# Two transformer layers on one core: the first two steps written out, k's stacking rows of units 0 and 1 issued by ScalarE, the second layer's conditioning made in six pieces

**Profile.** How to read it: one execution, slowest core, us unless ns; L and a number is a source line. 1 busy time by engine, 2 the same in 40 slices (tenths; PEclk the granted TensorE clock), 3 DMA queues, 4 the chain that set the end, 5 groups by cost and what they waited for, 6 DMA issues and landing times.

```text
span 840.6 us, 14631 instructions
## 1 busy us (share of the span) xinstructions
PE 704.0 (84%) x5592; PEld 583.4 (69%) x5592; DVE 434.7 (52%) x854; ACT 409.4 (49%) x703; POOL 287.9 (34%) x299
## 2 busy tenths in 40 slices
PE   3769667999999999689895878698989889898977
PEld 3638356988788888577673756577667676766767
DVE  4242354465747465466654647356566665545240
ACT  2212264465555565454463563564636465554622
POOL 4112023153433425334242351733416152322343
PEclk9955595699999999699998999899999999999989
DMA  6348434334444354403132251130313222130100
GB/s 185 87 83 240 116 96 83 81 72 102 89 108 96 84 117 84 110 14 115 22 85 77 98 141 52 49 95 2 102 41 81 61 71 59 32 97 3 43 19 17
DMA packets 110248, 67.45 MB, mean 80 GB/s; under 512 B 41242, under 2 KB 108042, under 8 KB 110180
## 3 DMA queue, kind: packets, MB, share of 16 engines
q1 hardware_dynamic: 109764, 66.27, 31.5%
q10 hardware_dynamic: 416, 0.26, 0.1%
HBM read 30.27 MB, written 7.11 MB: 44 GB/s over the span
## 4 chain that ended last, share of the span: by engine, by line
PE 43%; DVE 19%; ACT 10%; POOL 9%; SPq 8%; issue 8%; DMA 2%; ACTq 1%; POOLq 0%; DVEq 0%
DVE mx L914 8%; PE ps L1352 8%; PE ps L1157 7%; PE ps L1183 4%; PE ps L1334 3%; POOL g_lo L470 3%; SPq L341 3%; PE ps L1247 3%; PE ps L1316 3%; PE ps L1099 3%; SPq L325 3%; PE ps L1286 2%; POOL qk_row L478 2%; PE ps L1239 2%; DVE ss L876 2%
## 5 line engine op out<-in xcount | busy, mean ns | idle before, releaser
L470 POOL TENSOR_TENSOR g_lo<-g_y,g_hi 128x768 fp32r<-128x768 f32 x48 | 87.8, 1841 | 249.4 <-ACT g_hi L651 249.4
L1334 PE MATMUL ps<-hs,w 128*128 128x256 f32 (+1 forms) x1008 | 141.7, 293 | 8.1 <-ACT g_y L646 4.6
L1334 PEld LDWEIGHTS ps<-hs,w 128*128 128x128 f32 (+1 forms) x1008 | 127.1, 192 | 18.9 <-ACT g_y L646 8.3
L627 ACT ACTIVATE prob<-ps 128x1024 f32<-128x1024 f32 x96 | 98.4, 1025 | 69.9 <-PE ps L1278 37.6
L1352 PE MATMUL ps<-w,g_hi 128*128 128x288 f32 x576 | 126.7, 305 | 0.1
L1352 PEld LDWEIGHTS ps<-w,g_hi 128*128 128x128 f32 x576 | 95.4, 192 | 4.7 <-POOL g_lo L470 0.3
L914 DVE TENSOR_REDUCE mx<-ps 128x4 f32<-128x1024 f32 x64 | 78.4, 1225 | 38.2 <-PE ps L1247 38.2
L646 ACT ACTIVATE g_y<-ps 128x256 f32<-128x256 f32 x144 | 54.9, 382 | 86.7 <-PE ps L1334 70.0
L1352 PE MATMUL ps<-w,g_lo 128*128 128x288 f32 x288 | 89.3, 310 | 0.0
L1157 PE MATMUL ps<-wqkv,hs 128*128 128x288 f32 (+1 forms) x448 | 81.7, 331 | 8.1 <-DVE wqkv L788 8.1
L1157 PEld LDWEIGHTS ps<-wqkv,hs 128*128 128x128 f32 (+1 forms) x448 | 69.5, 211 | 16.9 <-issue 11.8
(11 more groups left out here) (132 smaller groups left out, 1165.9 us busy)
## 6 DMA issues: line engine op xcount, KB each, us to landing
stack<-qk_h SPq DMA_DIRECT2D x128, 126.0 KB
stack<-qk_l SPq DMA_DIRECT2D x64, 126.0 KB
w_raw<-in_w SPq DMA_DIRECT2D x6, 576.0 KB, 5.9
w_raw<-in_w SPq DMA_DIRECT2D x6, 432.0 KB, 5.2
xp<-in_x SPq DMA_DIRECT2D x16, 144.0 KB, 3.0
ada_w<-in_ada_w SPq DMA_DIRECT2D x8, 288.0 KB
stack<-qk_h SPq DMA_DIRECT2D x128, 18.0 KB
v_scratch<-qk_row SPq DMA_DIRECT2D x16, 144.0 KB, 2.8
```

The lines of the kernel that those rows point to most:

```text
L470: pool.tensor_tensor(g_lo[:, 3 * j:3 * j + 3, :], g_y[:, (u + j) % 2, :, :], g_hi[:, 3 * j:3 * j + 3, :].bitcast(F32), ALU.subtract).then_ ...
L627: act.activation(prob[:, at:at + 2, :], ps[:, S0:S1 + 1, :], ACT.Exp).then_inc(exp_done, 1)
L1334: ins = pe.matmul(ps[:, (W0, W1)[m % 2], 0:TOK], w1[0:rows, b, m * P:(m + 1) * P], hs[0:rows, 1, a, :], start=(n == 0), stop=(n == len(PAS ...
```

**Old kernel.**

| what | value |
|---|---|
| time, median of 3 runs | 844.38 us (841.57 to 846.53) |
| the profiled execution: its own time | 842.85 us |
| the profiled execution: span | 840.6 us |
| PE busy | 704.0 us (84%) |
| DVE, ACT, POOL busy | 434.7, 409.4, 287.9 us |
| mean granted TensorE clock | 0.916 |
| chain that ended last | PE 43%, DVE 19%, ACT 10%, POOL 9%, SyncE's queue 8%, issue 8% |

**Task.**

```python
# layer 0
ada = silu(c) @ ada_w + ada_b                      # c: 8 x 288, ada_w: 288 x 1728
shift_a, scale_a, gate_a, shift_m, scale_m, gate_m = split(ada, 6)
x = x + gate_a * attention(layernorm(x) * (1 + scale_a) + shift_a)
x = x + gate_m * mlp(layernorm(x) * (1 + scale_m) + shift_m)       # exact gelu
# layer 1: its own weights
mod = silu(c) @ ada_w.T + ada_b
shift_a, scale_a, gate_a, shift_m, scale_m, gate_m = split(mod, 6)
x = x + tanh(gate_a) * attention(rmsnorm(x) * (1 + scale_a) + shift_a)  # q, k rms-normalised per head
x = x + tanh(gate_m) * mlp(rmsnorm(x) * (1 + scale_m) + shift_m)        # tanh gelu
```

**Patch.** Steps -2 and -1 are no longer run through the general step function; each engine has them written out, in an order of its own. x of unit 0 is loaded first. The two layers' conditioning is separated: layer 0's second half goes between the q, k products of unit 1 and the maxima of unit 0, its two gate rows to the end of the written-out part and to step 0. Layer 1's conditioning weights are loaded in six pieces of 288 columns, one at the start of each of steps 0 to 5, into a tile of their own, and each piece is multiplied at the end of that step, into PSUM bank M1. k's rows (6 of the 24 stacking DMAs) of units 0 and 1 are issued by ScalarE. The high and low parts of layer 0's weights of the projection and of the first MLP product are made in step 0, those of the second in step 1. The store of layer 0's gates is still waited for by SyncE ahead of its step 0, that of layer 1's in step 8.

```diff
 # SyncE
+            def load_piece(k):
+                wait(sp, ada_ps, 4 + k if k > 0 else 0)
+                at = k * ADA_KIND if k < 4 else 4 * ADA_KIND + (k - 4) * D
+                sp.dma_start(ada_piece[:, 0:2, :], A["ada_w1"][:, 0:2, at:at + D]).then_inc(piece_in, 16)
...
             def step(n):
...
+                if 0 <= n < 6:
+                    load_piece(n)
+                if n == 6:
+                    store_gates(1)
...
-                if n == -2:
-                    load_ada(1, 0)
-                    load_ada(1, 1)
-                    load_w1(0)
-                    store_gates(0)
-                if n == -1:
-                    sp.wait_ge(ada_ps, 6)
-                    load_w2(0)
-                    store_gates(1)
-                    sp.wait_ge(gates_out, 32)
...
+            load_ada(0)
+            load_wqkv(0)
+            load_ada(1)
+            load_xp(1)
...
+            stack_rows(0, 0)
+            stack_tail(0)
+            load_xp(2)
+            v_to_groups(0)
+            stack_rows(1, 0)
+            stack_tail(1)
+            load_xr(0)
+            load_wproj(0)
+            v_to_groups(1)
+            store_gates(0)
+            sp.wait_ge(gates_out, 16)
+            for n in range(0, NU + 2):
                 step(n)
 # ScalarE
+            modulate(1, 0)
+            stack_rows(0, 1)
...
+            qk_high(1, 0)
+            qk_high(1, 1)
+            stack_rows(1, 1)
 # VectorE
                 for k in range(4):
+                    if n == 0 and k == 3:
+                        gate_row(1)
+                        rest_low(wproj_raw, wproj, 0, D, 2)
+                        rest_low(w1_raw, w1, 0, QKW, 3)
                     if is_unit(X) and layer_of(X) == 0:
                         maxima(X, k)
...
+                if 0 <= n < 6:
+                    piece_out(n)
 # TensorE
+            def condition_piece(k, u):
+                pe.wait_ge(piece_in, 48 * (k + 1))
+                pe.wait_ge(mx_done, n_chunks(u + 1))
+                if k < 4:
+                    ins = kind_product(lambda m, blk: ps[0:m, M1, blk * NB:(blk + 1) * NB], ada_piece, 0)
+                else:
+                    ins = gate_product(ps[0:NB, M1, 0:D], ada_piece, 0)
+                ins.then_inc(ada_ps, 1)
...
                 chunk(3)
+                if n == 0:
+                    condition_gate(1)
                 down(3)
...
-                if n == -2:
-                    condition(0, 1)
-                if n == -1:
-                    condition(1, 0)
-                    condition(1, 1)
+                if 0 <= n < 6:
+                    condition_piece(n, X)
...
+            condition(0)
+            transpose_z(0, 0)
...
+            for i in range(5):
+                qk_block(0, i)
+            transpose_z(1, 0)
...
+            for i in range(4):
+                qk_block(1, i)
+            condition(1)
+            for k in range(4):
+                max_scores(0, k)
...
+            transpose_max(0)
+            condition_gate(0)
+            for n in range(0, NU + 2):
                 step(n)
```

More of the change, by code:

```diff
@@ L185, in build @@
         set_up, b2_chain, fill_in, zero_in = sem("set_up"), sem("b2_chain"), sem("fill_in"), [sem("zero_in0"), sem("zero_in1")]
-        ada_in = [[sem(f"ada_in{l}{p}") for p in range(2)] for l in range(2)]
+        ada_in, piece_in = [sem("ada_in0"), sem("ada_in1")], sem("piece_in")
         ada_ps, mod_set, rows_set, tanh_done, gates_out = (
@@ L225, in _, with load_ada @@
         def _(sp):
-            def load_ada(layer, part):
-                to, w, b, done = ada_w[layer], A[f"ada_w{layer}"], A[f"ada_b{layer}"], ada_in[layer][part]
+            def load_ada(part):
+                to, w, b, done = ada_w0, A["ada_w0"], A["ada_b0"], ada_in[part]
                 kinds = slice(2 * part, 2 * part + 2)
@@ L301, in store_gates @@
                 wait(sp, tanh_done, layer)
-                sp.dma_start(gates_dram[layer].rearrange("b g d -> b (g d)"), ada_rows[layer]).then_inc(gates_out, 16)
+                sp.dma_start(gates_dram[layer], ada_rows[layer]).then_inc(gates_out, 16)
             def stack_rows(u, side):
@@ L330, in stack_tail @@
                 sp.wait_ge(qkl_done, 3 * u + 3)
-                for side in range(2):
+                for side in sides:
                     for half in range(2):
@@ L362, in v_to_groups @@
                              v_dram[par].rearrange("(j g) (h d) -> h j g d", j=8, h=H)).then_inc(v_in[par], 16)
[L364 to L379, removed]
             def step(n):
@@ L408, in step @@
                     stack_tail(R)
-                if is_unit(S):
+                if n == 0:
+                    load_w2(0)
+                if is_unit(S) and S > 0:
                     load_xr(S)
@@ L418, in step @@
                     load_w1(1)
-                if n == -2:
-                    load_ada(1, 0)
-                    load_ada(1, 1)
-                    load_w1(0)
-                    store_gates(0)
-                if n == -1:
-                    sp.wait_ge(ada_ps, 6)
-                    load_w2(0)
-                    store_gates(1)
-                    sp.wait_ge(gates_out, 32)
-            for n in range(-2, NU + 2):
+            for half in range(NT):
+                sp.dma_start(xp[:, half, :], A["x"][0, P * half:P * half + P, :].rearrange("(j r) d -> r j d", r=H)).then_inc(xp_in, 16)
+            sp.dma_start(c_t[:, :, :], A["c_t"]).then_inc(c_in, 16)
+            for tile, name in ((ident, "ident"), (mask_w, "mask_w"), (gains, "gains"), (apart, "apart")):
+                sp.dma_start(tile[...], A[name]).then_inc(const_in, 16)
+            load_ada(0)
+            load_wqkv(0)
+            load_ada(1)
+            load_xp(1)
+            for layer in range(2):
+                sp.dma_start(b2_raw[:, layer * D:(layer + 1) * D], A[f"b2{layer}"][0:2, :]).then_inc(bias_in, 16)
+            sp.wait_ge(set_up, 3)
+            for half in range(2):
+                for side in range(2):
+                    sp.dma_start(stack[64 * half + KDATA:64 * half + KMAX, 0, side, :].rearrange("p (h t) -> p h t", t=P).bitcast(F32),
+                                 apart_r[:, side, :].unsqueeze(1).to_broadcast([8, H, P]).bitcast(F32)).then_inc(fill_in, 16)
+                sp.dma_start(stack[64 * half + KMAX:64 * half + KSUM, 0, 1, :].rearrange("p (h t) -> p h t", t=P).bitcast(F32),
+                             ones_r[0:1, :].unsqueeze(1).to_broadcast([1, H, P]).bitcast(F32)).then_inc(fill_in, 16)
+            stack_rows(0, 0)
[10 more added lines that the diff above has]
+            for n in range(0, NU + 2):
                 step(n)
@@ L517, in step @@
                     h_lo(O, 1)
+                if n == 1:
+                    for c in range(3):
+                        w2_low(0, c)
                 if is_unit(O):
@@ L541, in _ @@
             pool.memset(v_sb[:, :, :, DH:DH + 1].rearrange("p a t e -> p (a t) e"), 1.0).then_inc(set_up, 1)
+            norm_scale(0, 0)
             blocks_low(wqkv_raw, wqkv, 0, wq_hi, wq_lo)
-            for n in range(-2, NU + 2):
+            h_lo(0, 0)
+            norm_scale(1, 0)
+            h_lo(1, 0)
+            for n in range(0, NU + 2):
                 step(n)
@@ L547, in _, with load_w1, stack_rows, rest_high @@
         def _(act):
+            def load_w1(layer):
+                for blk, slot in ((0, 3), (1, 4), (2, 2)):
+                    act.dma_start(w1_raw[:, slot, :], A[f"w1{layer}"][:, blk, :]).then_inc(w1_in, 16)
+            def stack_rows(u, side):
+                if u > 0:
+                    act.wait_ge(ordq_done, 2 * u)
+                    act.wait_ge(ordk_done, 2 * u)
+                act.wait_ge(qkh_done, 3 * u + 1 + side)
+                act.wait_ge(qkl_done, 3 * u + 1 + side)
+                for half in range(2):
+                    for part, tile in enumerate((qk_h, qk_l, qk_h)):
+                        to = stack[64 * half + DH * part:64 * half + DH * part + DH, 0, side, 0:14 * P]
+                        src = tile[0:BLK, 2 * TOK * side:2 * TOK * (side + 1)].rearrange("r (a f t) -> r a f t", a=2, f=2)[:, :, half, :]
+                        act.dma_start(to.rearrange("d (h a t) -> d h a t", h=7, a=2).bitcast(F32),
+                                      src.bitcast(F32)).then_inc(stacked(u)[0], 16)
+            def rest_high(raw, c, end, tmp):
+                wait(act, wr_done, tmp)
+                act.activation(sq[0:KREM, 0:end - c].bitcast(F32R), raw[0:KREM, 2, c:end], ACT.Copy).then_inc(wt_done, 1)
             def blocks_high(raw, w, layer, w_in, dmas, hi, tmp, width):
@@ L757, in step @@
                             squares(R, i // 3)
+                    if n == 0 and i == turn:
+                        act.wait_ge(b2_chain, 2)
+                        blocks_high(wproj_raw, wproj, 0, wp_in, WP_DMAS, wp_hi, 2, D)
+                        blocks_high(w1_raw, w1, 0, w1_in, W_DMAS, w1_hi, 3, F)
+                    if n == 1 and i == 4:
```

(119 more changed lines are left out.)

110 lines of the change are left out of this document (39 added, 71 removed).

**Forecast.** The prediction took TensorE to bound the kernel from about 160 us on, behind a serial start. A start 40 us shorter, minus 13 us for the pieces, gave about 27 us: 817 us, range 802 to 833 us.

**Outcome.** Faster: a run takes 1.2% less time than it did.

| what | before | after |
|---|---|---|
| time, median of 5 runs each | 843.01 us (840.67 to 846.53) | 833.22 us (829.59 to 835.34) |
| ratio to before, 95% interval | | 0.9878 (0.9838 to 0.9917) |
| the profiled execution: its own time, span | 842.85, 840.6 us | 829.59, 827.3 us |

The kernel became 9.8 us faster; the five runs of before are the three behind the 844.38 us above and two more. The profiled execution of after is the shortest of its five (the spans of the others are 829.8 to 832.5 us), so a difference of 3 us between two traces says little by itself.

The account below looks back on a forecast made before the run.

Parts of the forecast that it names:

- TensorE bounds the kernel behind the start: From about 160 us on, TensorE was taken as the bound: 38.05 us busy in a stretch of 40 us at full clock.
- the pieces would cost 10 to 15 us: Steps TensorE bounds: five of layer 1's six conditioning pieces, each 2.2 to 3.4 us of TensorE, add 10 to 15 us.
- piece 0 falling into waiting time: The first of layer 1's six conditioning pieces was expected to fall into waiting time, unlike the other five.
- the first exponentials would come near 60 us: Serial start: first exponentials near 60 us instead of 100.65 us, with layer 1's conditioning gone and issues on two queues.
- unit 0's stacking end near 37 us: Serial start: with 18 instead of 24 issues of about 0.77 us on SyncE, unit 0's stacking ends near 37 us.
- the one from the start to unit 2: SyncE, held by the gates' store, stacks unit 2 from about 80 to 100 us; its maxima start near 108 us.
- these 40 us: Unit 2's maxima: some 40 us earlier than the 147.89 us of before, counted whole as gain in the forecast time.
- near 75: Late in step 0: VectorE copies the second row of layer 0's gates near 75 us, which holds up SyncE's store.
- 40 less 13: Whole kernel: 40 us from the earlier start minus 13 us for the pieces, about 27 us gained, giving 817 us.
- ScalarE's share of the issues: Serial start: issues spread over two queues, leaving SyncE 18 instead of 24 issues of about 0.77 us per unit.

**Why the prediction missed.**

The direction was right and the size was not: 27 us were forecast (817 us, 802 to 833), 9.8 us came (833.22 us).

**The main cause of the measured outcome.** Taking layer 1's conditioning out of the start and shortening the start brought the first exponentials forward by 31.5 us, from 100.7 to 69.2 us. The steps behind them gave most of it back (step n is counted from the first exponentials of unit n to those of unit n + 1). Making that conditioning in six pieces at the ends of steps 0 to 5 costs about 12.6 us: with nearly all of the six products left out, and their loads, waits and copies kept, the kernel took 820.74 us (0.9729 of before, 0.9683 to 0.9774) instead of 833.22 us (0.9878, 0.9838 to 0.9917), and steps 2 to 5 sank from 165.4 to 152.1 us, against 150.0 before. And steps 0 and 1 became 6.9 us longer, with work and waits that were moved into them and a lower clock in step 0 (0.64 against 0.89). Step 6 returned 4.6 us, at a clock of 0.90 against 0.81.

**That TensorE bounds the kernel behind the start** was right: 38.21 us busy in the stretch from 200 to 240 us.

**That the pieces would cost 10 to 15 us** was right in size, and half right in its making. It was reckoned as TensorE's own time for each piece, 2.2 to 3.4 us at one clock or the other, with piece 0 falling into waiting time; five such pieces are 11 to 17 us, and 10 to 15 was a slip that did not matter. A piece took about 2 us at full clock; the rest comes from stretches of half clock. The granted clock of steps 2 to 5 was 0.90, 0.95, 0.96 and 0.96 with the products, 1.00 without them and 1.00 before. Piece 0 did fall into waiting time for the larger part. Its product (3.53 us) follows its load directly in the chain of waits, but with nearly all of it left out TensorE waited 1.85 us for the row of maxima in its place, and step 0 was no shorter (39.1 against 37.8 us). The Trainium skill, page "TensorE: Matmul & The Clock Gate", section "Part 1: The HAM clock gate (the "warmup" mystery)", says that the engine's clock has two rates and that its recent activity decides between them. These traces agree as far as they go: leaving out the pieces' products changed the clock, from between 0.90 and 0.96 to 1.00, of steps in which nothing else was changed.

**That the first exponentials would come near 60 us** was 9 us too early. The forecast counted the issues (18 instead of 24 of 0.77 us on SyncE) and had unit 0's stacking end near 37 us. The issues ended at 40.3 us, and the last row landed 8.77 us after its issue began, because ScalarE had just issued the first MLP weights, three loads of 576 KB, on its own queue. With these loads issued behind the reordering it landed after 2.0 us and the reordering began 6.7 us earlier. The Trainium skill, page "DMA: Bandwidth & Descriptors", section "Queues, rings and completion order", says that SyncE's and ScalarE's queues run on the same 16 DMA engines; the trace agrees, with 8.77 and 2.0 us. But then the row of maxima landed 6.1 us after its issue instead of 2.7, with unit 1's rows of k ahead of it on ScalarE's queue, and step 0 ran at a clock of 0.54 instead of 0.64, and the 3.3 us by which the first exponentials came earlier were lost in step 0: the time stayed at 831.12 us (0.9874). The six issues that the change gave to ScalarE for unit 1 stand in this chain as well, from 57.38 to 62.39 us, ahead of unit 0's last maximum at 63.34 us. What the whole 9 us would have been worth is not shown.

**The step that failed is the one from the start to unit 2**: that SyncE, held up by the store of the gates, stacks unit 2 from about 80 to 100 us, that its maxima begin near 108 us, and that these 40 us carry over whole. Unit 2's maxima began at 126.3 us, against 147.9 before: 21.6 us earlier, not 40. About half of what is missing was missing at the first exponentials already, which came 31.5 us earlier and not 40; another 9.9 us went from there to unit 2's maxima. VectorE copied the second gate row at 92.28 us, not near 75, so that the stacking was issued from 97.5 to 117.7 us. Yet the stacking was not what the maxima waited for: in the kernel with both gate rows made ahead of step 0 it was issued from 93.33 us, and the maxima began later, at 131.5 us. The trace of after, at the last issue of unit 2's stacking and at its first reordering (start us, us, engine, line, operation, what, count, and the idle time before it with what ended it):

```profile
116.96 0.77 SPq L348 DMA_DIRECT2D stack<-qk_h  x1
...
121.17 1.11 PE L1381 MATMUL ps<-stack 63*128 63x128 f32 x8
...
122.43 0.69 DVE L1001 CAST stack<-stack 128x1024 fp32r<-128x1024 f32 x1 [1.80 <-PE ps L1381]
```

The reordered copy in `stack` has one buffer in layer 0, so unit 2 may be reordered only when the last scores of unit 1 have been taken from it, 4.7 us behind that issue's end. It was so before the change too (a row of the chain of waits, then one of the time line):

```profile
133.37 2.99 DMA xr<-in_x
```

```profile
143.95 0.69 DVE L922 CAST stack<-stack 128x1024 fp32r<-128x1024 f32 x1 [1.88 <-PE ps L1278]
```

Unit 2's stacking ended at 133.33 us, and its reordering began 10.6 us later, behind unit 1's last scores (L1278). The stacking had held up step 1 by another way: SyncE issued the load of unit 0's x (`xr`) behind it. The change loads that x ahead of step 0, so this delay is gone, but the scores stay. The forecast took the end of the stacking for the cause of the maxima. The loop of scores, reordering, maxima, negation and scores of the next unit sets a step here, and the forecast had left it out. Into that loop the change put new links: the second gate row of layer 0 (3.07 us), the weights' high and low parts that VectorE and ScalarE make ahead of unit 1's last maximum (TensorE waited 6.43 us for it), and piece 0. With the second gate row made earlier, piece 0 loaded earlier and the weight parts behind the maxima, step 0 took 35.9 us instead of 37.8, and the kernel 833.30 us: the links came back elsewhere, the weight parts as 9 us between the negation and unit 0's normalisation. Half clock is another part. Step 0 before and after (stretch, length, busy per engine, granted clock, DMA share, GB/s):

```profile
100.70:126.90 26.20, 18.23 (x193) 15.12 (x194) 12.56 (x20) 15.15 (x24) 5.87 (x5) 0.89 0.45 128
```

```profile
69.20:107.00 37.80, 29.15 (x217) 22.06 (x218) 17.67 (x31) 16.96 (x28) 9.84 (x7) 0.64 0.41 87
```

TensorE is busy 10.9 us longer there. The gate row and piece 0 are 6.6 us of that (3.07 and 3.53); the other 4.3 us I put down, as an estimate, to the lower clock. Six multiplications that nothing reads, put ahead of step 0 in the kernel with the links moved, shortened the step from 35.9 to 33.5 us and the kernel to 829.41 us (0.9845, 0.9797 to 0.9893, against 0.9903, 0.9869 to 0.9937). How the 11.6 us by which step 0 grew divide between weight parts, gate row, piece and clock is not settled: no run took the weight parts out, and none brought the clock of step 0 back to 0.89.

**The sum with what was measured**: 21.6 us earlier at unit 2's maxima, less 12.6 us for the pieces, is 9.0 us; 9.8 us came. The forecast had 40 less 13. That the two agree so well is partly luck: the 21.6 us are of one trace, and the 12.6 us of medians with intervals of some 5 us to either side. Within the traces alone the sum is 31.5 us at the first exponentials, less 6.9 and 15.4, plus 4.1 behind step 5, which is the 13.3 us between the two profiled executions.

**ScalarE's share of the issues** is a small part: with SyncE issuing k's rows again the kernel took 835.43 us (0.9921, 0.9890 to 0.9952), an interval that overlaps that of the change.

**What to carry to other kernels.**

Before counting work that leaves a serial start as gained, follow the chain on to the first step that repeats, and list its loop with every buffer that has only one copy: a gain ahead of it counts only as far as that loop lets it through. Work that is cut into pieces and spread over steps that TensorE bounds is not hidden, it is paid in each of them, here together with a lower clock (13.3 us in four steps); whether it does better where TensorE waits for something was not tried, but for the piece in step 0. A bulk load on another queue delays small transfers that someone waits for (8.77 us against 2.0), and moving it behind them is worth only what the next wait lets through: here none of it came through.

**What the hardware showed that was not expected.**

The pieces' products changed the clock of the steps that they end. A piece is 18 or 6 instructions and some 2 us in a step of 40 us in which TensorE is hardly ever idle (38.6 us busy of 40.4). In the five traces with the six pieces whole each of steps 2 to 5 but one has half-clock stretches, with a mean clock of 0.88 to 0.97. The kernel before and the one with a single multiplication left of each piece have 1.00 there. Step 6 goes the other way: 0.90, once 0.84, with the pieces whole, 0.81 before.

VectorE's copy of 128x16 values took up to 1315 ns out of SBUF and never more than 175 ns out of PSUM. The slow one, from 190.27 to 191.58 us, ran while GpSimd subtracted the low parts of the first MLP product (a first instruction from 189.73 to 191.56 us). Another copy out of SBUF, at 105.6 us with GpSimd idle, took 164 ns. The Trainium skill, page "SBUF — State Buffer", section "SBUF: two separate sides", says that VectorE and GpSimd share a pair of ports of SBUF, and that an instruction of GpSimd, or one of VectorE in a mode that needs both ports, holds the pair for its whole length. The two durations out of SBUF agree with that.
